# Which engine splits the expert activations: all high parts on ScalarE, all low parts on VectorE

## What was changed

From step 3 of each routed block, ScalarE copies all chunks to `ghid_high`, VectorE subtracts all chunks to `ghid_low`, waiting for ScalarE's copy, and GpSimd keeps the additions to the residual alone. Steps 0 to 2 stay as they were.

```diff
         FIRST_BY_DVE = 3
 
         def low_part(fc, g, c):
-            mine, before = g >= FIRST_BY_DVE and c >= fc // 2, max(0, g - FIRST_BY_DVE) * (fc // 2)
-            if mine:
-                return True, before + c - fc // 2 + 1
-            return False, g * fc - before + c + 1
+            if g >= FIRST_BY_DVE:
+                return True, (g - FIRST_BY_DVE) * fc + c + 1
+            return False, g * fc + c + 1
...
                 def high(n):
                     g, c = divmod(n, fc)
-                    if low_part(fc, g, c)[0]:
-                        return
                     act.wait_ge(R["hid"], n + 1)
                     activate(ghid_high[:, g % 2, c, :], ghid[:, g % 2, c, :], ACT.Copy).then_inc(R["hh"], 1)
...
                     for c in range(fc):
                         if low_part(fc, g, c)[0]:
-                            dve.wait_ge(R["hid"], g * fc + c + 1)
-                            link(nc.vector.tensor_copy(ghid_high[:, g % 2, c, :], ghid[:, g % 2, c, :]))
+                            dve.wait_ge(R["hh"], g * fc + c + 1)
                             tt(ghid_low[:, g % 2, c, :], ghid[:, g % 2, c, :], ghid_high[:, g % 2, c, :], ALU.subtract)\
                                 .then_inc(R["hld"], 1)
```

## The program it belongs to

```python
# block 2: H 128, F 512, gelu, with biases; 1024 tokens
router_logits = jnp.einsum('bth,eh->bte', x, router_w)
topk_values, topk_indices = jax.lax.top_k(router_logits, TOP_K)
topk_weights = jax.nn.softmax(topk_values.astype(jnp.float32), axis=-1).astype(x.dtype)
h1 = jnp.einsum('bth,efh->btef', x, w1) + b1
h1 = jax.nn.gelu(h1, approximate=False)
expert_outputs = jnp.einsum('btef,ehf->bteh', h1, w2) + b2
...
# block 4: D 128, F 256, silu, no biases; 1024 tokens
h = jax.nn.silu(jnp.einsum('bsd,edf->ebsf', x, w1))
y = jnp.einsum('ebsf,efd->ebsd', h, w2)
out = jnp.einsum('ebsd,bse->bsd', y, combine)
```

## The kernel as it stood

| | |
|---|---|
| Median of 3 runs | 1439.1 us (1434.15 to 1443.22) |
| The profiled execution, its own time | 1438.49 us |
| Its span | 1436.7 us |
| TensorE busy | 1229.8 us, 86% |
| VectorE busy | 1059.7 us, 74% |
| ScalarE busy | 853.5 us, 59% |
| GpSimd busy | 891.0 us, 62% |
| Granted TensorE clock, mean | 0.955 |

### One profiled run, no edit

The page is one execution under the profiler, slowest core; times in us unless marked ns, Lnnn a source line. Parts: engine busy times, 40 slices in busy tenths (PEclk is TensorE's granted clock), DMA queues, the critical chain, the costliest instruction groups (busy, mean ns, idle before and its releaser), DMA issues.

```text
span 1436.7 us, 36265 instructions
## 1 busy us (share of the span) xinstructions
PE 1229.8 (86%) x14280; PEld 809.6 (56%) x14280; DVE 1059.7 (74%) x2166; ACT 853.5 (59%) x1859; POOL 891.0 (62%) x729
## 2 busy tenths in 40 slices
PE   8899897969998779888888888888888888885686
PEld 4577576758777555555455545554555454543364
DVE  2664579877775688787778777887888778884587
ACT  1010074634554678777777777777777777763454
POOL 0344275657888778686757676767666666660065
PEclk9898999989999899999999999999999999996899
DMA  7001000031110000000100010001001100000000
GB/s 321 1 0 44 23 1 0 1 134 45 44 45 1 2 3 32 17 17 19 31 18 17 19 32 18 17 19 36 14 17 31 35 3 17 19 2 1 0 0 16
DMA packets 8302, 39.94 MB, mean 28 GB/s; under 512 B 1176, under 2 KB 2072, under 8 KB 7472
## 3 DMA queue, kind: packets, MB, share of 16 engines
q1 hardware_dynamic: 8112, 37.36, 7.3%
HBM read 36.83 MB, written 0.52 MB: 26 GB/s over the span
## 4 chain that ended last, share of the span: by engine, by line
PE 40%; ACT 20%; DVE 19%; issue 11%; POOL 8%; DMA 0%; ACTq 0%; POOLq 0%; DVEq 0%; SPq 0%
PE ps L319 40%; ACT prob L753 7%; ACT scratch L753 4%; ACT norm L753 3%; POOL scratch L1423 3%; DVE rw_low L998 2%; DVE swp_odd L1262 2%; POOL probn L1423 2%; DVE w L1298 2%; ACT region_h L753 2%; DVE rw_high L1110 2%; POOL region_h L1423 1%; DVE ghid_high L1186 1%; DVE scratch L998 1%; DVE scratch L1262 1%
## 5 line engine op out<-in xcount | busy, mean ns | idle before, releaser
L753 ACT ACTIVATE prob<-srow,qbias,qfac 128x32 f32<-128x32 f32 x768 | 253.8, 405 | 82.5 <-POOL probn L1423 74.5
L1423 POOL TENSOR_TENSOR ghid_low<-region_h,ghid_high 128x512 fp32r<-128x512 f32 x133 | 189.8, 1449 | 118.4 <-ACT ghid_high L753 117.1
L753 ACT ACTIVATE scratch<-ps 128x512 f32<-128x512 f32 x310 | 172.6, 589 | 141.6 <-PE ps L319 109.1
L1298 DVE STREAM_TRANSPOSE w<-probn 32x256 f32<-32x256 f32 x384 | 167.4, 436 | 56.1 <-POOL probn L1423 29.6
L1423 POOL TENSOR_TENSOR scratch<-scratch,trig 128x512 f32<-128x512 f32 x96 | 122.8, 1279 | 133.7 <-DVE scratch L1262 133.7
L1423 POOL TENSOR_TENSOR swp_odd<-swp_odd,trig 128x512 f32<-128x512 f32 x96 | 123.1, 1282 | 96.6 <-DVE swp_odd L1262 96.6
L319 PE MATMUL ps<-w,region_a 128*64 128x128 f32 x1536 | 112.5, 292 | 52.3 <-DVE w L1298 52.3
L753 ACT ACTIVATE region_h<-ps 128x512 f32<-128x512 f32 x144 | 84.8, 591 | 119.1 <-PE ps L319 117.2
L319 PEld LDWEIGHTS ps<-w,region_a 128*64 128x64 f32 x1536 | 88.5, 144 | 99.3 <-DVE w L1298 52.8
L1423 POOL TENSOR_TENSOR x_res<-x_res,scratch 128x512 f32<-128x512 f32 x48 | 64.2, 1340 | 87.5 <-DVE scratch L1001 64.8
L319 PE MATMUL ps<-xs_high,w_high 128*128 128x512 f32 x192 | 91.9, 478 | 27.1 <-ACT norm L753 14.1
(11 more groups left out here) (219 smaller groups left out, 3148.5 us busy)
## 6 DMA issues: line engine op xcount, KB each, us to landing
l2w<-in_l SPq DMA_DIRECT2D x24, 512.0 KB, 4.0
region_a<-in_gw SPq DMA_DIRECT2D x9, 768.0 KB, 4.3
region_b<-in_l SPq DMA_DIRECT2D x1, 4612.0 KB, 25.3
region_a<-in_ew SPq DMA_DIRECT2D x2, 2048.0 KB, 12.6
l2w<-in_l SPq DMA_DIRECT2D x6, 384.0 KB, 3.1
region_b<-in_l SPq DMA_DIRECT2D x1, 2068.0 KB, 7.6
w<-in_w SPq DMA_DIRECT2D x1, 1220.0 KB, 6.2
l2w<-in_l SPq DMA_DIRECT2D x6, 192.0 KB, 2.4
```

Of the source, the lines that this page charges most:

```text
L753: return nc.scalar.activation(out, in_, func, **kw)
L1298: nc.vector.transpose(pbd4[rows, k % 2, :, rows], probn[rows, :].rearrange("p (u k) -> p u k", k=SEQ))\
L1423: return nc.gpsimd.tensor_tensor(out, a, b, op)
```

## Timing with the edit

The kernel now needs 1.8% less time.

The changed kernel took 1413.45 us (median of 4 runs, 1411.63 to 1417.33) against 1440.13 us before (4 runs). The ratio is 0.9821, 95% interval 0.9801 to 0.984: 26.7 us less. The profiled execution has a span of 1409.7 us against 1436.7.

A forecast was written before the change was run, and what follows sets the result against it. The prediction took VectorE to set the pace in both routed blocks, its long instructions lying where GpSimd works. From 1439 us it took 14 (block 2) and 9 (block 4), giving 1416, taken as 1418 for remaining waits; range 1408 to 1431.

The forecast's parts named there:

- VectorE sets the pace of both blocks: Blocks 2 and 4: TensorE idles until VectorE splits the next expert's weights or scales an output, 26 us together.
- The exchange of 39 copies for 39 subtractions is worth little by itself: VectorE's path in block 2: 26 copies, 21.1 us, leave and as many subtractions, 18 us at 0.69 each, come.
- About 10 us of VectorE for an expert of block 2, below TensorE's 12: Block 2: 8 subtractions, 2 scalings, the shortest split and one wait for GpSimd's addition cost about 10 us, against 14.1.
- Block 2 gains 14 us, nearly all of TensorE's idle time there: Block 2: TensorE's waits of 11.9 us for the split and 2.9 for the scaling nearly vanish, winning 14 us.
- Block 4 gains 9 us, at 7.5 us an expert: Block 4: an expert takes 7.5 us against 8.9, a gain of 9 us over 6 to 7 experts.
- The chain that was named: Block 4: spread, ScalarE's copy, the scaling, then the split stay behind the matmuls; 7.5 us an expert expected.
- ScalarE's longer queue fits: Block 2: ScalarE, idle 26.5 us waiting for TensorE, has room for its longer queue.
- the strongest way to a slower kernel: VectorE's low parts wait for ScalarE's last copy, delaying the split: 0.8 us in 26 steps, 1450 us; slower 0.02.
- The sum: Whole kernel: 1439 less 14 and 9 gives 1416 us, taken as 1418 because some waits would remain.

## Afterwards

### Why the prediction was right, and where its sizes were off

**The main cause.** The gain comes from GpSimd no longer subtracting beside VectorE. With the changed kernel's program kept and 39 unused subtractions given back to GpSimd alone, the time went from 1413.45 to 1434.98 us, 21.5 of the 25.7 us that separate the changed kernel from the 1439.19 us of before. VectorE's split subtraction went with it: 1569 ns before (mean, 196 to 275 us), 680 after, 1334 with the unused subtractions. TensorE waits for exactly that instruction at each new expert. The row of the kernel before, 196 to 275 us:

```profile
L998 DVE TENSOR_TENSOR rw_low<-region_b,rw_high 128x512 fp32r<-128x512 f32 x11 | 16.9, 1569 | 0.0
```

The copies count too, with the smaller share. With GpSimd's subtractions moved to VectorE and VectorE's 39 copies left where they were, the kernel took 1422.92 us, 16.3 less than before. With the copies moved to ScalarE and GpSimd's subtractions left where they were it took 1429.9, 9.3 less. The change does both.

This is what the Trainium skill says on the page "SBUF — State Buffer", section "Who interferes with whom": a VectorE instruction with two SBUF inputs contends with a GpSimd instruction that reads SBUF, and not with one that only writes it. The traces agree on both halves: beside GpSimd's unused subtractions VectorE's took 1334 ns in the mean; with memsets, which only write, in their place, they took 680 ns and the kernel 1413.13 us.

**VectorE sets the pace of both blocks.** Right. Its rows shortened, and an expert went from 14.12 to 11.81 us in block 2 and from 8.87 to 7.57 us in block 4.

**The exchange of 39 copies for 39 subtractions is worth little by itself.** Right as it was meant, with GpSimd as busy as before: the changed kernel with GpSimd's unused subtractions makes nearly that exchange and took 4.2 us less than before (95% interval of the ratio 0.9957 to 0.9995). It is the difference of two larger terms: the copies handed to ScalarE gave 9.3 us, and the 39 subtractions taken on beside a GpSimd that reads as much as before cost 5.1 (1434.98 - 1429.9).

**About 10 us of VectorE for an expert of block 2, below TensorE's 12.** Right: from 244.46 to 256.27 us VectorE is busy for 9.67 us of the 11.81, and TensorE has a matmul under way in all of them; it waits 0.6 and 1.1 us in the whole block. The steady experts of block 2 are now bound by TensorE.

**Block 2 gains 14 us, nearly all of TensorE's idle time there.** The mechanism was right, the term too small: 17.4 us. Two things were missing in it. First, the forecast read TensorE's idle time from matmul rows, 11.9 and 2.9 us. A matmul's row lasts about 0.39 us while matmuls start every 0.23, so the last row before a wait covers some of it. The weight-load rows show the same waits as 14.4 us for the split and 4.3 us for the scaling in that stretch, 18.7 together, and after the change 1.7 and 1.7, a difference of 15.3 us. Before (195 to 315 us), then after (195 to 296 us):

```profile
L319 PEld LDWEIGHTS ps<-ghid_high,rw_high 128*128 128x128 f32 x57 | 11.1, 195 | 6.5 <-DVE scratch L1001 4.3
L319 PEld LDWEIGHTS ps<-u_high,rw_high 128*128 128x128 f32 x52 | 10.2, 195 | 16.2 <-DVE rw_low L998 14.4
...
L318 PEld LDWEIGHTS ps<-ghid_high,rw_high 128*128 128x128 f32 x56 | 10.5, 188 | 3.8 <-DVE scratch L998 1.7
L318 PEld LDWEIGHTS ps<-u_high,rw_high 128*128 128x128 f32 x50 | 9.4, 188 | 3.5 <-DVE rw_low L995 1.7
```

Second, the forecast had no term for TensorE's clock. In the kernel before, TensorE waited 4.85 us for the weight split in the middle of block 2, and the granted clock was 0.58 of full speed in the 3.7 us that followed, mostly at the lower of its two levels (1.2 and 2.4 GHz); matmuls started 0.43 us apart:

```profile
248.88 0.80 PE L319 MATMUL ps<-u_high,rw_high 128*128 128x512 f32 x1 [4.43 <-DVE rw_low L998]
...
250.32 0.63 PE L319 MATMUL ps<-u_high,rw_high 128*128 128x512 f32 x1
...
252.46 0.39 PE L319 MATMUL ps<-u_high,rw_high 128*128 128x512 f32 x1
```

At the end of the block, after a wait of 2.30 us, the clock was 0.55 from 292.5 to 296.3 us. In the changed kernel the wait at the first place was 1.54 us, the one at the second 0.75, and the clock was 1.00 through the whole block. With the unused subtractions on GpSimd it fell again in the middle, to 0.93 and 0.90 (240 to 250 and 250 to 260 us). Counted from the starts of the same matmuls, the slow stretches cost the kernel before 1.4 and 1.6 us (an estimate from one trace of each kernel). With the 15.3 us that is 18.3, 0.9 more than the block gained, so the two readings are not an exact sum. No run kept the waits and took away the slow stretches.

**Block 4 gains 9 us, at 7.5 us an expert.** Right in kind and nearly in size: 8.2 us, at 7.57 us. The chain that was named stays: the spread of the routing weights by a matmul, ScalarE's copy of it, the scaling, the weight split. One expert of the changed kernel in order of time:

```profile
1367.75 1.09 ACT L752 ACTIVATE scratch<-ps 128x512 f32<-128x512 f32 x2 [0.60 <-PE ps L426]
...
1368.43 0.69 DVE L995 TENSOR_TENSOR scratch<-ps,scratch 128x512 f32<-128x512 f32 x1 [0.35 <-issue]
...
1369.04 1.61 DVE L1107 CAST rw_high<-region_b 128x256 fp32r<-128x256 f32 x2
...
1369.20 1.29 POOL L1419 TENSOR_TENSOR x_res<-x_res,scratch 128x512 f32<-128x512 f32 x1 [2.27 <-DVE scratch L995]
...
1370.57 0.75 DVE L995 TENSOR_TENSOR rw_low<-region_b,rw_high 128x256 fp32r<-128x256 f32 x2
...
1371.37 0.19 PEld L318 LDWEIGHTS ps<-u_high,rw_high 128*128 128x128 f32 x1 [0.87 <-DVE rw_low L995]
```

Behind the split comes TensorE, which has waited 0.87 us. The two casts take 1.61 us beside GpSimd's addition, which the scaling has just released; the same pair takes 0.48 us where GpSimd is idle (at 1344.88 us of the kernel before). No run moved that addition, so what it costs was not measured by itself.

**ScalarE's longer queue fits.** Right: its idle time ahead of the activations in block 2 fell from 26.5 to 6.9 us. VectorE does wait for ScalarE's copies, 9.9 us in block 2 and 8.2 in block 4, which was the strongest way to a slower kernel. In block 2 it costs little, since TensorE is hardly held up; in block 4 no run took the wait away. The forecast's price of that way does not come out of its own terms: 0.8 us in each of 26 steps is 20.8 us, which on 1439 gives 1460 us and not 1450.

**The sum.** The two terms, 14 and 9 us, gave 1416, and 2 us were added for waits that would remain: 1418. By the traces of one run each the terms were 17.4 and 8.2, 2.6 more together, and the 2 us were not needed: 4.6 in all, the distance from 1418 to the measured 1413.45. That these figures meet so evenly is in part luck: the profiled run also had the stretch ahead of block 2 shorter by 2.7 us and the attention block longer by 1.4, neither of which was traced to the change, and the median of before moved from 1439.1 to 1440.13 us with its fourth run.

### What to carry to other kernels

Before an operation is put on GpSimd to relieve VectorE, compare the shortest and the longest row of VectorE's operations on SBUF. If the long ones stand beside GpSimd's rows, the help costs VectorE time: here GpSimd's 39 subtractions saved VectorE 27 us of work and made the kernel 16 us slower than VectorE doing them too. Read TensorE's waits from its weight-load rows as well as from the matmul rows, and look at the granted clock behind the longest of them: a wait that goes can bring back more than its own length.

### What the runs showed that was not expected

- A memset on GpSimd does not touch VectorE's subtractions, but it may hold a cast. In the changed kernel with 39 memsets added on GpSimd the first pair of weight casts of block 2 took 4.57 us against 3.00 without them, with two memsets right beside them:

```profile
195.47 4.57 DVE L1107 CAST rw_high<-region_b 128x512 fp32r<-128x512 f32 x2
196.39 1.30 POOL L1419 TENSOR_TENSOR x_res<-x_res,scratch 128x512 f32<-128x512 f32 x1
197.62 2.14 POOL L1442 MEMSET swp_odd<- 128x1024 f32 x2
```

The second cast ends only at 200.04 us, after the second memset (199.76). The same section of the page "SBUF — State Buffer" in the Trainium skill counts `cast` among the operations that can take the shared pair of ports, where one side blocks the other fully; the trace agrees for this pair. Another pair of block 2, which met the end of two memsets, took 1.04 us against 0.75.

- GpSimd's own rows vary less: its addition of 128x512 took between 1.40 and 1.58 us in the mean in block 2, depending on the kernel, and 1.29 us in block 4 in all of them. Which of VectorE's instructions lengthens it was not separated.
